# Attention and expert layer on one core: the weighing of V moved ahead of the scores two blocks later, the turn of q and k behind them

## The edit

On TensorE the weighing of a block no longer ends its own step: from the second block of a batch on it stands in the next step, behind the first two `turn`s and directly ahead of `score`, and `qkt` comes behind `score`. The batch's last block is weighed at the end of the batch. On VectorE `weighted` follows into the next step, and `take_qkt` stands behind the first `masked`. ScalarE's order is as it was; no wait is changed.

```diff
--- before.py
+++ after.py
@@ -808,10 +808,12 @@
                     k = b * BLOCKS + i
                     turn(k, i, 0)
                     turn(k, i, 1)
+                    if i >= 1:
+                        weigh(b * BLOCKS + (i - 1), i - 1)
+                    if i + 1 < BLOCKS or not last:
+                        score(b * BLOCKS + (i + 1), (i + 1) % BLOCKS)
                     if i + LEAD_QKT < BLOCKS or not last:
                         qkt(b * BLOCKS + (i + LEAD_QKT), (i + LEAD_QKT) % TB, k)
-                    if i + 1 < BLOCKS or not last:
-                        score(b * BLOCKS + (i + 1), (i + 1) % BLOCKS)
                     if i >= BLOCKS - TB and not last:
                         xt((b + 1) * TB, i % TB, qkv_bank)
                     if i == TB:
@@ -822,7 +824,7 @@
                     if i < BLOCKS - TB or not last:
                         proj(b * BLOCKS + (i + LEAD_PROJ), (i // TB + 1) % G, i % TB, qkv_bank,
                              after_xt=(b + 1) * TB if i >= BLOCKS - TB else None)
-                    weigh(k, i)
+                weigh(b * BLOCKS + (BLOCKS - 1), BLOCKS - 1)
 
             every_batch(pe, batch)
 
@@ -1117,17 +1119,21 @@
                     k = b * BLOCKS + i
                     more = i + 1 < BLOCKS or not last
                     k1, q1 = b * BLOCKS + (i + 1), (i + 1) % TB
+                    if i >= 1:
+                        weighted(b, b * BLOCKS + (i - 1), i - 1)
+                    if more:
+                        masked(k1, q1, 0)
                     if i + LEAD_QKT < BLOCKS or not last:
                         j = i + LEAD_QKT
                         take_qkt(b * BLOCKS + j, j // TB % G, j % TB)
                     if more:
-                        masked(k1, q1, 0)
                         masked(k1, q1, 1)
                     evac_pt(k, i)
                     if more:
                         masked(k1, q1, 2)
                         masked(k1, q1, 3)
-                    weighted(b, k, i)
+                    if i == BLOCKS - 1:
+                        weighted(b, k, i)
                     if more:
                         invert(k1)
                     if i in NORM_X_AT and not last:
```

## The program it belongs to

```python
# x: (4, 512, 512); 16 heads of 32
def attn(x, Wq, Wk, Wv, Wo):
    q, k, v = proj(Wq), proj(Wk), proj(Wv)
    q, k = rope(q), rope(k)
    scores = einsum('bhqd,bhkd->bhqk', q, k) / sqrt(32)
    probs = softmax(where(causal, scores, min), axis=-1)
    attn = einsum('bhqk,bhkd->bhqd', probs, v)
    return einsum('bsi,oi->bso', merge_heads(attn), Wo)
x = x + layernorm(attn(layernorm(x)))
x = x + layernorm(moe(layernorm(x)))   # 64 experts, 8 of them for each token
```

## The kernel as it stood

| | |
|---|---|
| median of 3 runs | 1173.39 us (1172.31 to 1174.42) |
| the profiled execution's own time / span | 1172.27 us / 1170.4 us |
| mean granted TensorE clock | 0.977 |
| busy over the span: TensorE, VectorE, ScalarE, GpSimd | 1074.4, 670.3, 505.3, 630.5 us |
| 160 to 260 us: TensorE, VectorE, ScalarE, GpSimd busy | 95.67, 60.41, 65.76, 35.25 us; granted clock 0.98 |
| 260 to 360 us: the same | 97.98, 63.52, 66.51, 39.52 us; granted clock 1.00 |
| 60 to 460 us: `weigh` (L800), `qkt` (L735), `turn` (L780) on TensorE: idle before | 3.8, 3.0, 6.8 us |

### Its profile

How to read it: one execution, slowest core, us unless ns; L and a number is a source line. 1 busy time by engine, 2 the same in 40 slices (tenths; PEclk the granted TensorE clock), 3 DMA queues, 4 the chain that set the end, 5 groups by cost and what they waited for, 6 DMA issues and landing times.

```text
span 1170.4 us, 24429 instructions
## 1 busy us (share of the span) xinstructions
PE 1074.4 (92%) x6281; PEld 724.3 (62%) x6282; DVE 670.3 (57%) x2288; ACT 505.3 (43%) x1421; POOL 630.5 (54%) x648
## 2 busy tenths in 40 slices
PE   5999899899999979988869999999999999999973
PEld 3555566555566546555547777777777777677621
DVE  5666566556666668867635544544444444454447
ACT  2666566566666644436622222222222222222223
POOL 3433333433333313321148788887888888788824
PEclk9999999999999999989989999999999999999987
DMA  9700000000000052100169999999999999997796
GB/s 316 288 2 1 3 1 1 2 2 1 1 2 2 1 196 84 63 19 19 66 198 213 219 215 251 236 237 238 256 231 251 243 228 277 258 230 151 114 326 252
DMA packets 66279, 166.73 MB, mean 142 GB/s; under 512 B 15378, under 2 KB 17170, under 8 KB 66080
## 3 DMA queue, kind: packets, MB, share of 16 engines
q0 software_dynamic: 38496, 83.95, 32.5%
q1 hardware_dynamic: 27712, 81.88, 19.9%
HBM read 119.85 MB, written 62.65 MB: 156 GB/s over the span
## 4 chain that ended last, share of the span: by engine, by line
PE 66%; DMA 18%; DVE 6%; issue 5%; ACT 2%; POOL 2%; POOLq 0%; DVEq 0%; SPq 0%; ACTq 0%
PE ps L721 15%; PE ps L982 12%; DMA sum_rows<-x_t,idx 11%; PE ps L780 6%; PE ps L993 6%; DMA x_t<-x_rows,idx 5%; PE ps L838 4%; PE ps L750 4%; PE ps L800 4%; PE ps L966 3%; PE ps L874 2%; PE ps L735 2%; PE ps L890 2%; PE ps L854 1%; POOL x_t L464 1%
## 5 line engine op out<-in xcount | busy, mean ns | idle before, releaser
L982 PE MATMUL ps<-big,work 128*128 x1264 | 300.1, 380 | 0.0
L470 POOL DMA_INDIRECT sum_rows<-x_t,idx x157 | 249.9, 1592 | 53.8 <-issue 40.2
L982 PEld LDWEIGHTS ps<-big,work 128*128 128x128 f32 x1264 | 228.7, 191 | 24.8
L464 POOL DMA_INDIRECT x_t<-x_rows,idx x159 | 166.3, 1046 | 58.9 <-issue 29.0
L721 PE MATMUL ps<-big 128*128 128x384 f32 x512 | 180.1, 495 | 2.1 <-ACT big L539 1.7
L390 POOL TENSOR_TENSOR work<-qkv_all,rope_sb 128x256 f32<-128x256 f32 x64 | 46.8, 731 | 243.6 <-ACT qkv_all L544 243.6
L675 ACT ACTIVATE work<-ps 128x512 f32<-128x512 f32 x159 | 95.0, 597 | 185.4 <-PE ps L966 114.2
L993 PE MATMUL ps<-big,work 128*128 x314 | 160.9, 594 | 0.6 <-issue 0.5
L966 PEld LDWEIGHTS ps<-ident_sb,x_t 128*128 128x128 f32 x636 | 78.3, 142 | 105.9 <-issue 71.9
L1087 DVE CUSTOM_DVE_ANT_0 ps<-ps,mask_sb 128x128 f32<-128x128 f32 (+3 forms) x256 | 120.5, 512 | 24.1 <-PE ps L750 23.4
L563 ACT ACTIVATE work<-ps,neg_max 128x128 f32<-128x128 f32 (+3 forms) x256 | 132.5, 528 | 3.3 <-DVE neg_max L1087 2.2
(11 more groups left out here) (184 smaller groups left out, 1471.7 us busy)
## 6 DMA issues: line engine op xcount, KB each, us to landing
big<-experts SPq DMA_DIRECT2D x65, 768.0 KB, 14.4
sum_rows<-x_t POOLq DMA_DIRECT2D x4, 2048.0 KB
big<-sum_rows SPq DMA_DIRECT2D x8, 768.0 KB, 9.6
x_rows<-work SPq DMA_DIRECT2D x16, 256.0 KB, 2.0
sum_rows<-attn_t POOLq DMA_DIRECT2D x2, 2048.0 KB
out<-x_sb SPq DMA_DIRECT2D x16, 256.0 KB, 6.1
x_sb<-x SPq DMA_DIRECT2D x3, 1024.0 KB, 10.5
x_t<-sum_rows SPq DMA_DIRECT2D x4, 768.0 KB, 13.1
```

The source lines that it names most:

```text
L464: pool.indirect_dma_start(rows[:, q, :], None, x2_rows, bass.IndirectOffsetOnAxis(ap=idx[:, q, 0:1], axis=0), bounds_check=last_row, oob_i ...
L470: pool.indirect_dma_start(all_sums, bass.IndirectOffsetOnAxis(ap=idx[:, q, 1:2], axis=0), y_sb[:, q, :], None, bounds_check=last_sum, oob_ ...
L982: mm = pe.matmul(ps[:, 2 + p, 0:GATEUP], rows_t[:, p, c, :], w_ring[:, slot, c * GATEUP:(c + 1) * GATEUP], start=(c == 0), stop=(c == DC - 1))
```

## Expected

The prediction took TensorE's in-order stream to bound the attention stage: 22 us of new waits less 15 us of savings made 7 us more, 1180.5 us, range 1167 to 1192.

## Timing with the edit

The edit cost 1.0% of the run time.

| | before | after |
|---|---|---|
| median of 6 runs | 1173.76 us (1172.31 to 1174.86) | 1186.14 us (1182.84 to 1188.04) |
| ratio | | 1.0104, 95% interval 1.0088 to 1.012 |
| the profiled execution's own time / span | 1172.27 / 1170.4 us | 1188.04 / 1186.2 us |
| first matmul of the attention to first of the output projection | 7.6 to 423.0 us | 7.1 to 435.5 us |

The change costs 12.4 us. In the profiles the attention stage is 13.0 us longer (428.4 for 415.4 us), and what comes behind it, which the change doesn't touch, 3.2 us (750.7 for 747.5 us). The after profile is that of its slowest run, 15.8 us behind that of before, so I read differences of stretches from it, and the total from the medians.

The account below looks back on a forecast made before the run.

Parts of the forecast that it names:

- TensorE's in-order stream bounds the stage: Attention stage, 160 to 260 us: TensorE busy 95.67 of 100 us, nearly all in one in-order stream; only gaps can change.
- A new wait of 0.5 to 0.6 us in blocks of one to three key tiles, none with four, 22 us in all: TensorE's turn of the denominators waits for VectorE's later copy of turned q and k: 22 us added.
- The wait of `qkt` for the scaled output halves, 6 us: TensorE's turn of q and k: with scores between, about half its wait remains, 6 us saved over 16 rounds.
- One change of the matmul's tile shape less per block, 0.1 us each, 6 us: Weighing and scores side by side on TensorE spare one tile-shape change per block, about 0.1 us each, 6 us.
- About 3 us saved at the ends of batches: Ends of batches: the weighing's own waits for its transposed probabilities shrink, perhaps 3 us saved.
- Scores, mask and exponentials still fit behind the projection: Each block's chain of score, mask and exponential was claimed still to fit behind the projection; no time added for it.
- the savings of 15 us: Attention stage: halved wait of q and k's turn 6 us, tile-shape changes 6, ends of batches 3.
- The forecast's time for the other side, 1160 us: Tile-shape change costs more than read and the copy comes just in time: only savings stay, 1160 us; chance of faster 0.27.

## Looking back

### Why the prediction was right about slower, and which terms of its sum were too large

The kernel took 1186.14 us where 1180.5 was forecast (range 1167 to 1192): slower, as said, by 12.4 us instead of 7. That the total came this near owes something to luck: the forecast put the new waits too high by 3 us and the savings too high by 9 us, and the two errors offset each other in part.

**The main cause is the new place of VectorE's copy of the turned q and k, behind the first mask reduction, while TensorE's turn of the denominators (`turn_rden`) still waits for that copy ahead of the projection.** With the copy alone put back ahead of the mask, and TensorE's new order kept, the kernel took 1174.87 us: of the 12.4 us 1.8 were left against the kernel before, measured beside it. With the copy alone moved behind the mask, in the kernel before, it took 1212.25 us, 40.8 us more than before. The order of TensorE alone costs little (1174.87 us, for 1173.05 us of the kernel before). So the two moves do not add up. Once the copy is late, `turn_rden` comes 1.80, 2.14 and 2.49 us after the scores' start in blocks of one, two and three key tiles, whether `qkt` (the turn of q and k) stands ahead of the scores or behind them; behind them, its own time falls under the wait.

In the profiles the copy's part shows most cleanly in 41 of the 64 blocks: the third to the twelfth of each of the three looped batches and the second to the twelfth of the last. All of them ran at the full granted clock. Against before they took 10.2 us more with the whole change, 2.8 us more with the copy put back, and 27.0 us more with the copy's move alone.

Point by point:

- *TensorE's in-order stream bounds the stage.* It held: the waits added at `turn_rden` came out in the time. From the third `turn` (the transposes of the third head's probabilities) to `turn_rden` it took 19.2 us more over 64 blocks in the trace with the whole change (38.5 to 57.7 us), with a stage 13.0 us longer, and 35.2 us more (to 73.8) with VectorE's move alone, with a stage 43.6 us longer.
- *A new wait of 0.5 to 0.6 us in blocks of one to three key tiles, none with four, 22 us in all.* The mechanism and the sizes of one wait held (0.58, 0.52 and 0.44 us, and nothing at four), the total was 19.2 us: the sum was 3 us, or a seventh, too high. The kernel keeps the outputs of `qkt`, `weigh` and `turn_rden` in one PSUM bank, and its readers and writers apart by semaphores. The Trainium skill, "PSUM — Partial Sum Buffer", section "PSUM bank collisions raise a hardware error", says that two engines must not touch one bank and quadrant at a time, even at different columns, so the wait can't simply be left out; no run here shows such a collision.
- *The wait of `qkt` for the scaled output halves, 6 us.* It held, though the forecast read it as 0.47 and 0.24 us in blocks of one and two key tiles, for 0.41 and 0.20. Ahead of `qkt` the first two `turn`s took 0.68 and 0.69 us where they need 0.27 and 0.49, a wait of 0.61 us a round; with the scores between, 0.29 us is left, nearly all of it in the block with four key tiles, whose next scores are the shortest (0.69 us from scores to `qkt`, for 0.43 us needed). That is 5 us saved.
- *One change of the matmul's tile shape less per block, 0.1 us each, 6 us.* This step failed in size. The projection's eight matmuls give way after 2.65 us instead of 2.68, and `turn` before `weigh` takes 0.03 to 0.04 us more than before `turn_rden`; what a round gets shorter by once the waits are taken out is 0.2 us (1.5 - 0.3 - 1.0), not 0.4, so about 3 us over the stage. Whether all of it is the tile shape isn't shown. I had read the 0.1 us off a sequence that also held waits and unlike instructions. The Trainium skill, "TensorEngine Tiling (Array Packing)", section "Key Properties", says that a change of tiling mode drains TensorE. By that rule one drain a block goes away; the trace agrees with a small cost at most, 0.05 us a block.
- *About 3 us saved at the ends of batches.* The four blocks of a batch that also turn the next batch's x became 1.4 us shorter together, from projection to projection, 4.1 us in three batches. But the last batch's final three blocks, which have no projection, became 2.3 us longer (16.3 for 14.0 us from the first `turn_rden` of the last four to the last): there TensorE waits for the exponentials, and `weigh`, which used to fill that time, now stands behind them. I had not counted that. Part of it may be the clock: the lower level was granted there from 419.8 to 426.6 us in the trace with the whole change, and not in that of before.
- *Scores, mask and exponentials still fit behind the projection.* They do in blocks that have one: at full clock the projection gives way after 2.65 or 2.66 us.

So the savings of 15 us were the term that failed worst. The stretches up to `turn_rden` grew by 19.2 us and the stage by 13.0, so all the rest together saved 6.1 us, for 15 forecast. By place, without those stretches: the 41 blocks named above saved 3.9 us, the blocks that turn x 5.2 us, the first blocks of the second to fourth batch 0.2 us; against that stand 0.4 us ahead of the attention's first projection for a later block, 1.2 us in the second blocks of the three looped batches, where the lower clock lasted longer, and 1.5 us in the last four blocks. The forecast's time for the other side, 1160 us, is also 1.6 us above what 1173.4 less 15 gives.

What was ruled out: that the new place of `weigh` (the multiplication with V) costs time (with `qkt` and its copy moved and `weigh` left at the end of its block, the kernel took 1190.86 us, 4.7 us more than the whole change), and that the new wait only shows slack of another chain. With `turn_rden` put behind the projection, so that the wait falls under it, the kernel took 1177.30 us, 8.8 us less, although half of the wait came back as `weigh`'s wait for ScalarE's copy of the denominators, which then stood behind four exponentials.

Nor does the granted clock carry the verdict. The stretch from 20 to 60 us of the three kernels before, after, and with the copy alone put back:

```profile
20.00:60.00 40.00, 36.68 (x255) 22.04 (x253) 22.75 (x78) 24.08 (x80) 20.85 (x34) 0.96 0.77 284
```

```profile
20.00:60.00 40.00, 35.51 (x244) 21.50 (x243) 22.05 (x72) 21.67 (x71) 20.42 (x33) 0.91 0.77 285
```

```profile
20.00:60.00 40.00, 36.16 (x248) 22.05 (x246) 21.11 (x68) 21.57 (x70) 20.66 (x35) 0.91 0.76 282
```

The clock (third number from the end) is 0.96, 0.91 and 0.91. Up to the end of the attention TensorE was granted the lower level (1.2 GHz, 0.5) for 10.2, 23.9 and 20.5 us in the three profiles. The kernel with the copy put back has nearly as much of it as the whole change, and is 11.3 us faster. Nor can the clock be behind the 10.2 us of the 41 blocks above, which ran at the full level in every one of these profiles. What the 13.7 us more of the lower level cost elsewhere in the trace with the whole change was not measured apart.

### What to carry to other kernels

When two instructions change places on one engine, follow every semaphore that the later one raises to the waits on the in-order engine that bounds the stage: here a copy of 0.42 us behind a reduction of 0.70 us cost 40.8 us alone, as it stood ahead of a projection that had nothing to do with it. Size such a wait as the difference of two arrivals, from start-to-start times (when the copy lets go, when the waiter gets there), and don't add up the costs of two moves: moving the waiter later hides part of what moving the copy costs. Before counting gains from fewer changes of tile shape, compare equal sequences without waits in them.

### What the runs showed of the hardware that was not expected

- Between two passes of the loop over batches TensorE stands still for about 3 us (2.89 us before, 3.26 us after, at the second such place), in both kernels, and the lower clock is granted around the end of that gap. The timeline of after at such a place, and the stretch from 240 to 260 us, of after and then of before:

```profile
240.00 0.74 PE L780 MATMUL ps<-ident_sb,work 128*128 128x128 f32 x2 [3.26 <-issue]
```

```profile
240.00:260.00 20.00, 19.12 (x110) 11.45 (x111) 10.86 (x34) 11.64 (x39) 4.59 (x8) 0.86 0.01 2
```

```profile
240.00:260.00 20.00, 19.94 (x177) 12.35 (x176) 11.78 (x36) 13.71 (x42) 7.04 (x13) 1.00 0.01 2
```

  The clock is 0.86 in that stretch of after, where the gap ends at 240.0 and the lower level was granted from 238.8 to 245.7 us. It is 1.00 in the same stretch of before, as there the gap ended at 235.1 and the lower level, from 235.8 to 239.2 us, was over by then. In the profiles it was granted at such places for 3.4 or 6.8 us at a time. Which kernel gets the longer stretches, and why, was not tested.
- From a semaphore's last raiser to the waiter's start the profile often names "issue" ahead of the true cause: of `turn_rden`'s waits with the whole change it put 10.8 us down to issue and 2.1 us to the copy, though `turn_rden` started 0.52 or 0.53 us after the copy's start in 37 of 38 blocks of one to three key tiles that turn no x.
